# Causal mask of the maximum pass moved to a matmul, and one maximum per score bank

**Profiler page.** How to read it: one execution, slowest core, us unless ns; L and a number is a source line. 1 busy time by engine, 2 the same in 40 slices (tenths; PEclk the granted TensorE clock), 3 DMA queues, 4 the chain that set the end, 5 groups by cost and what they waited for, 6 DMA issues and landing times.

```text
span 223.4 us, 3073 instructions
## 1 busy us (share of the span) xinstructions
PE 191.6 (86%) x1027; PEld 127.1 (57%) x1027; DVE 130.7 (59%) x438; ACT 85.5 (38%) x172; POOL 57.9 (26%) x91
## 2 busy tenths in 40 slices
PE   5995988869999199997389867999999999999980
PEld 1454645455576054755247534546888878877780
DVE  6433699564768244987135963413447739398544
ACT  2130213543666134877142867184411422123210
POOL 8987000130222201322032883038002000020002
PEclk9997998895899656999769999799999999999998
DMA  5489955969059920006300000000000000002002
GB/s 150 180 129 117 118 69 90 227 237 112 3 174 198 148 53 0 6 3 100 43 6 2 1 1 4 0 0 0 3 0 0 1 3 1 0 0 97 0 0 94
DMA packets 6668, 13.24 MB, mean 59 GB/s; under 512 B 1398, under 2 KB 1654, under 8 KB 6390
## 3 DMA queue, kind: packets, MB, share of 16 engines
q1 hardware_dynamic: 6364, 12.51, 29.8%
q10 hardware_dynamic: 288, 0.52, 0.8%
HBM read 5.51 MB, written 1.05 MB: 29 GB/s over the span
## 4 chain that ended last, share of the span: by engine, by line
PE 67%; DMA 13%; DVE 11%; issue 3%; SPq 2%; ACT 2%; POOL 0%; DVEq 0%
PE bank L876 15%; PE bank L805 9%; PE bank L766 9%; PE bank L910 7%; PE bank L793 7%; DMA own_slots<-qk 5%; PE bank L747 5%; DVE bank L594 4%; DMA x1T<-nm_hi 4%; PE bank L829 3%; SPq L333 2%; DMA early<-wqkv_dram 2%; PE bank L753 2%; PE bank L888 2%; DMA own_slots<-nm_lo 2%
## 5 line engine op out<-in xcount | busy, mean ns | idle before, releaser
L594 DVE CUSTOM_DVE_ANT_0 bank<-bank,mask 128x512 f32<-128x512 f32 (+3 forms) x128 | 59.8, 517 | 31.5 <-PE bank L766 29.8
L499 ACT ACTIVATE pt<-bank 128x512 f32<-128x512 f32 (+1 forms) x88 | 47.1, 562 | 39.5 <-PE bank L793 38.9
L766 PE MATMUL bank<-own_slots 96*128 96x512 f32 (+3 forms) x112 | 37.5, 403 | 9.8 <-DMA own_slots<-qk 7.7
L427 POOL TENSOR_SCALAR_AFFINE_SELECT pt<-pt 128x512 f32<-128x512 f32 x32 | 20.1, 636 | 97.6 <-ACT pt L499 97.6
L876 PE MATMUL bank<-x1T,qk 128*128 128x512 f32 x144 | 36.3, 402 | 0.0
L766 PEld LDWEIGHTS bank<-own_slots 96*128 96x128 f32 x112 | 21.6, 216 | 24.0 <-DVE mx L594 10.1
L793 PE MATMUL bank<-own_slots 98*128 98x512 f32 (+3 forms) x112 | 33.1, 358 | 1.8 <-DMA own_slots<-nm_lo 1.7
L876 PEld LDWEIGHTS bank<-x1T,qk 128*128 128x128 f32 x144 | 26.8, 192 | 7.7 <-issue 2.1
L805 PE MATMUL bank<-pt,vv 128*32 128x512 f32 (+3 forms) x256 | 27.8, 515 | 0.2 <-ACT ot L506 0.2
L793 PEld LDWEIGHTS bank<-own_slots 98*128 98x128 f32 x112 | 20.2, 199 | 5.3 <-issue 2.4
L910 PE MATMUL bank<-own_slots 128*128 128x256 f32 x144 | 20.3, 290 | 0.2 <-DVE own_slots L707 0.2
(11 more groups left out here) (94 smaller groups left out, 210.5 us busy)
## 6 DMA issues: line engine op xcount, KB each, us to landing
own_slots<-qk SPq DMA_DIRECT2D x42, 128.0 KB, 5.3
early<-wgu_dram SPq DMA_DIRECT2D x1, 1536.0 KB, 9.2
x<-x_dram SPq DMA_DIRECT2D x1, 1024.0 KB, 7.2
out_dram<-x SPq DMA_DIRECT2D x4, 256.0 KB, 2.7
x1T<-qk SPq DMA_DIRECT2D x6, 128.0 KB, 4.8
wd_raw<-wd_dram SPq DMA_DIRECT2D x1, 768.0 KB, 9.9
early<-wqkv_dram ACTq DMA_DIRECT2D x2, 256.0 KB, 5.6
early<-xT_dram SPq DMA_DIRECT2D x2, 256.0 KB, 5.3
```

Of the source, the lines that this page charges most:

```text
L427: nc.gpsimd.affine_select(out=v, in_=v, compare_op=ALU.is_ge, fill=0.0, base=0, pattern=[[0, QH], [1, P]], channel_multiplier=-1).then_inc ...
L499: nc.scalar.activation(pt[:, g % 2, heads[0]:heads[-1] + 1, SEG[j]:SEG[j] + w], s2_bank[n % 3][:, 0:w * len(heads)].rearrange("p (h n) -> ...
L594: last = nc.vector.tensor_tensor_reduce(scores, scores, mask[:, S - w:S], 1.0, MASKED, ALU.add, ALU.max, mx[:, g % 2, h, t:t + 1])
L766: last = nc.tensor.matmul(s1_bank[n % 3][:, m * w:m * w + w], stack[SLOT[g]][0:MAXROW, 1, h, t * P:t * P + P], stack[SLOT[g]][0:MAXROW, 0, ...
```

**Starting point.**

| what | of the profiled span |
|---|---|
| PE (matmul) busy | 191.6 us, 86%, 1027 instructions |
| PEld (weight load) busy | 127.1 us, 57%, 1027 instructions |
| DVE busy | 130.7 us, 59%, 438 instructions |
| ACT, POOL busy | 85.5 us, 57.9 us |
| chain that ended last | PE 67%, DMA 13%, DVE 11% |
| of that chain, the S1 matmuls (L766) | 9% |
| of that chain, the masked maxima (L594) | 4% |
| masked maxima (L594), 128 instructions | 59.8 us, mean 517 ns; idle before them for S1 matmuls 29.8 us |
| their accumulator reads, 128 instructions | 17.9 us, 140 ns each |

**Task.**

```python
# x: (2, 512, 256) float32, 16 heads, hd = 16
scores = jnp.einsum('bhqd,bhkd->bhqk', q, k) / sqrt(hd)
scores = jnp.where(causal_upper_triangle, -jnp.inf, scores)
attn = jax.nn.softmax(scores, axis=-1)
out = jnp.einsum('bhqk,bhkd->bhqd', attn, v)
x = layernorm(x + out.reshape(B, S, D) @ Wp.T)
x = layernorm(x + experts(x))      # softmax router, top 2 of 8, silu(g) * u
```

**Change tried.** In S1, one matmul per bank is added behind those of the heads: a 128 x 128 bf16 identity as weights, and the triangle of the mask (0 or -1e30, bf16, one copy per head of the bank) as moving data, accumulated on the diagonal block of each head. The head matmuls leave the accumulation open; only the bank's first one has the start flag. VectorE takes one `tensor_reduce` maximum over the bank, with no mask and nothing written back. GpSimd makes a mask of four triangles and a bf16 copy of the identity at the start.

```diff
-        mask = sb("mask", [P, S], BF16)
+        mask = sb("mask", [P, QH, P], BF16)
+        ident_b = sb("ident_b", [P, P], BF16)
...
-            make(nc.gpsimd.affine_select(out=mask[:, S - P:S], in_=mask[:, S - P:S], compare_op=ALU.is_ge, fill=MASKED, base=0,
-                                         pattern=[[-1, P]], channel_multiplier=1))
-            assert made == MASK_MADE
+            make(nc.gpsimd.affine_select(out=mask[:, :], in_=mask[:, :], compare_op=ALU.is_ge, fill=MASKED, base=0,
+                                         pattern=[[0, QH], [-1, P]], channel_multiplier=1))
...
+            make(nc.gpsimd.tensor_copy(ident_b[:, :], ident[:, :]))
...
                     dve.wait_ge(s1, n + 1)
-                    if n == 0:
-                        dve.wait_ge(consts, MASK_MADE)
-
-                    for m, h in enumerate(heads):
-                        scores = s1_bank[n % 3][:, m * w:m * w + w]
-                        last = nc.vector.tensor_tensor_reduce(scores, scores, mask[:, S - w:S], 1.0, MASKED, ALU.add,
-                                                              ALU.max, mx[:, g % 2, h, t:t + 1])
+                    scores = s1_bank[n % 3][:, 0:w * len(heads)].rearrange("p (h n) -> p h n", h=len(heads))
+                    last = nc.vector.tensor_reduce(mx[:, g % 2, heads[0]:heads[-1] + 1, t], scores, axis=AX.X, op=ALU.max)
                     last.then_inc(s1_read, 1)
...
+                    if g == 0 and u == 0:
+                        pe.wait_ge(consts, IDENT_MADE)
                     if n >= 3:
                         pe.wait_ge(s1_read, n - 2)
                     for m, h in enumerate(heads):
                         last = nc.tensor.matmul(s1_bank[n % 3][:, m * w:m * w + w],
                                                 stack[SLOT[g]][0:MAXROW, 1, h, t * P:t * P + P],
-                                                stack[SLOT[g]][0:MAXROW, 0, h, 0:w], start=True, stop=True)
-                    last.then_inc(s1, 1)
+                                                stack[SLOT[g]][0:MAXROW, 0, h, 0:w], start=(m == 0), stop=False,
+                                                skip_group_check=True)
+                    diag = s1_bank[n % 3][:, 0:w * len(heads)].rearrange("p (h n) -> p h n", h=len(heads))[:, :, w - P:w]
+                    nc.tensor.matmul(diag, ident_b[:, :], mask[:, 0:len(heads), :], start=False, stop=True,
+                                     skip_group_check=True).then_inc(s1, 1)
```

More of the change, by code:

```diff
@@ L68 @@
 NU = len(UNITS1)
[L70 to L73, removed]
+IDENT_MADE = 5
+SLOT_MADE = [0, 6, 7, 8]
+CONSTS = 10
 CONSTS_ALL = CONSTS + E + 8
```

**Effect.** New time over old: 1.0173, so slower.

With the change the kernel took 225.31 us (median of 20 runs, 222.69 to 230.48), the kernel before 223.98 us (median of 20 runs, 218.41 to 232.35): 1.3 us or 0.6% more, and the means differ by 1.2 +- 1.7 us (here and below the 95% interval of a difference of means). The ratio of the runs that lie near the fastest of each kernel is 1.0173, 95% interval 1.0124 to 1.0222, which is 3.8 us; it is larger than that of the medians because the runs of the kernel before scatter more and its best ones lie lower. So the change made the kernel slower by something between half a per cent and two; by the medians and means alone the difference is not clear of the scatter. The forecast was 229 us, 219 to 237. The execution profiled after the change took 227.82 us, 2.5 us above the median.

What follows compares the result with a forecast made beforehand. The prediction took VectorE as close to the limit in the first groups and TensorE as the limit later. It summed 225.6 + 10.5 (added matmuls) - 6.5 (faster maxima) to about 229 us, range 219 to 237 us.

Steps and rivals of the forecast that it cites:

- TensorE as the limit: Between 19.5 and 131 us: VectorE close to the limit in the first groups, TensorE later, busy all 20 us from 80 to 100.
- 6.5 us gained on VectorE: S1 maxima on VectorE: the amount subtracted in the sum for the plain maximum's gain, put at 5 to 8 us.
- 10.5 us paid on TensorE: S1 on TensorE: the amount added in the sum for the 88 added matmuls, put at 9 to 12 us.
- 5 to 8 us off the path: S1 maxima on VectorE: plain ones save about 9 us over eight groups, of which 5 to 8 us shorten the path.
- 9 to 12 us on the path: S1 on TensorE: 88 added matmuls cost 17 us in all, hidden in waits, leaving 9 to 12 us where TensorE limits.
- 0.19 us for each mask matmul: TensorE's order in S1: a short matmul can't hide the next 190 ns weight load, so each added one costs about 0.19 us.
- The strongest way to the other side: VectorE's handover paces TensorE beyond the first groups too: 9 us come off, added matmuls fall into waits, about 219 us.
- the 9 us named for it: S1 maxima on VectorE: about 7.2 us per group before and 6.1 after, or 9 us over eight groups.

**Why the prediction was right, and where its steps were wrong.**

The main cause: the mask matmuls lie on TensorE and lengthen its order by about 10 us, the faster maximum on VectorE returns nothing, and most of the cost does not show. A part of it falls into TensorE's waits, where its idle time fell from 19.3 to 15.7 us between the first S1 and the last S2 matmul. Another part comes back because TensorE, busier, spends about 10 us less at its lower clock level. Among runs with the same mean granted clock (0.919 to 0.935) the change cost 7.4 +- 1.9 us (221.1 and 228.5 us); over all runs, with its clock higher (a median of 0.942, against 0.911 to 0.918 in three series of the kernel before), it cost 1.3 us (224.0 and 225.3).

- **The direction, and TensorE as the limit: right, the number with luck.** The forecast was 229 us; the measured medians are 225.3 against 224.0. The step that VectorE's gain would not cover TensorE's cost held. But of its two terms, 6.5 us gained on VectorE and 10.5 us paid on TensorE, the first did not come, and the clock, which the forecast left out, gave back an amount of about that size. The errors offset each other. The largest chance, 0.40, was for slower by over 2%; what came lies within 2%, which had 0.35. The sum as written, 225.6 + 10.5 - 6.5, is 229.6, and it starts from a median of three runs that lies 1.6 us above that of twenty.
- **"5 to 8 us off the path" from VectorE: wrong.** The saving itself was sized well: plain maxima of 512 start 0.60 us apart, as forecast. The failure was to take idle weight loads for a loss. The forecast itself says that much of TensorE's 13.6 us of idle time for VectorE lies in the weight loads alone, and still takes most of the gain off the path. The waits of the trace before had it: 11.7 us were idle weight loads, all but about 2 of them under running matmuls, and only 1.9 us matmuls. With the plain maximum alone that idle time fell to 9.3 us, and the kernel took 223.3 us against 224.5, by the means 0.6 +- 2.7 us more; a gain of 5 us is outside that. With TensorE's clock held high it gave nothing either (219.7 us with it, 218.3 without). VectorE's idle time for the S1 matmuls rose from 29.8 to 45.4 us: the faster engine only waits longer.
- **"9 to 12 us on the path" from TensorE: mis-sized by what falls into waits, and by the clock.** The forecast was 0.19 us for each mask matmul. The trace shows 0.12 us at the higher clock level and 0.24 at the lower, from an S1 to a PV matmul: 0.51 to 0.63 us and 0.88 to 1.12 us. 88 times 0.12 us is 10.6 us of TensorE's order, if all banks cost alike. At the same clock 7.4 us of the change arrived, over all runs 1.3. With the mask matmuls added and nothing else changed, the kernel took 224.2 us against 224.5 (means 0.7 +- 2.4 us more).
- **The step that was missing: the clock.** The forecast took TensorE's speed as given, though the rows that it read show a granted clock of 0.84 from 20 to 40 us and 0.80 from 80 to 100. Over the runs whose clock was read, the mean granted clock was 0.875 to 0.934 without mask matmuls, 0.919 to 0.958 with 88 of them, and 0.944 to 0.967 with 176. An estimate from the medians of 0.911 and 0.942, the time below full clock being twice the missing share: 2 x 0.089 x 223 = 40 us at the lower level before, 2 x 0.058 x 224 = 26 us with the change. Were TensorE the limit in all of those 14 us, 7 us would come back, which is an upper bound.
- **That the clock sets the time, and does not only follow it,** is shown by filling the waits: 62 matmuls on zeros, put into TensorE's four longest DMA waits, raised the mean granted clock to 0.969 or above and took the kernel before from 224.6 to 215.4 us. In its trace without them the clock fell while TensorE waited 5.3 us for a DMA of the maxima (73 to 78 us), and stood at 0.50 from 80 to 88 us with TensorE busy throughout; with the waits filled it was 1.00 there. The Trainium skill, "TensorE: Matmul & The Clock Gate", section "HAM oscillation — how this bites in real kernels", describes that DMA waits between bursts of matmuls lower the clock for the work behind them; this trace agrees, with the 5.3 us wait and the 0.50 behind it.
- **"The strongest way to the other side", 219 us, if VectorE's handover set the pace beyond the first groups: refuted.** With the faster maximum alone 223.3 us were measured. (225.6 less the 9 us named for it is 216.6, not 219.)

What stays open: how the hidden cost divides between waits and clock rests on one profiled execution of each kernel. That added matmuls raise the clock, and that a higher clock shortens this kernel, is shown by runs that changed the one or the other. The 7.4 us at the same clock compare runs that happened to have it; no run set it. With the DMA waits filled the full change took 4.5 +- 2.7 us more than the kernel before (219.7 and 215.4 us), but up to 2.7 us of that is the filling, which outlasts a wait that is shorter with the change; a filling sized for the changed kernel was not tried. Why the plain maximum is, if at all, 1.4 us slower with filled waits was not tried either.

**What to carry to other kernels.**

Before work is moved from one engine to TensorE, read the waits of matmuls and of weight loads apart: here an idle weight load under running matmuls was no time to be won. Then read the granted clock in windows of some us around TensorE's DMA waits: where it stood at half behind a wait, added matmuls looked nearly free, and the pieces of the change could not be priced by medians alone. Compare runs of the same granted clock, or hold the clock up in all the variants, with a filling sized to each one's own waits; one sized to another variant takes away slack and adds a cost of its own. Here holding the clock up was worth 9.2 us, seven times what the change moved.

**What the runs showed of the hardware.**

The run-to-run scatter of this kernel is for the most part that of TensorE's clock: over 18 runs of the kernel before, 218.7 to 232.6 us, the time and the mean granted clock (0.927 to 0.875) have a correlation of -0.85, over the 20 runs of the change -0.81. With the DMA waits filled, the full change scattered over 3.2 us (12 runs, 217.9 to 221.1) where it had scattered over 7.8 us (20 runs); but the kernel before with filled waits still scattered over 7.4 us in six runs (211.6 to 219.0, clock 0.995 to 0.969). And the number of matmuls between the waits moves the clock too: its median was 0.918 with the plain maximum alone and 0.942 with the 88 mask matmuls alone. Filling the waits moved it further, from 0.911 to 0.978.
